# Sums of squares on TensorE, a new order of work around the second norm, and short products given whole arrays, in a one-layer vision tower

## The diff under test

1. TensorE adds the three channel blocks of the squares for all five tiles; GpSimd's additions are gone.
2. Around the second norm: VectorE scales the first sums of squares ahead of the last scan output; the residuals 0 and 1 go ahead of the low parts of the MLP's first weights; the first expert's low part moves behind residual 4, the second expert's behind the second half of turned rows; the low part of the MLP's second weights moves from VectorE (in the scan) to GpSimd (between the two factors). ScalarE makes the high parts of the MLP's first weights around the squares, and takes its tasks between the squares of the residual in another order.
3. Products with fewer rows than the others take whole operands: the last tile's turns have 128 rows in place of 64, the last group's products 108 in place of 36, the turned scores 72 in place of 16, the weights of expert 1 72 in place of 40. The rows past the end are zeros, or their columns are not read.

```diff
             def square_sum(k):
                 t0, m = TILES[k]
-                blocks = IC if t0 < ADDED else 1
-                if blocks == 1:
-                    pe.wait_ge(yz_sum, covering(k) - 3)
-                else:
-                    pe.wait_ge(yz_sq, covering(k))
-                for c in range(blocks):
+                pe.wait_ge(yz_sq, covering(k))
+                for c in range(IC):
...
 # GpSimd
+            g.memset(rows[:, NT - 1, :], 0.0).then_inc(past_short, 1)
+            g.memset(mix[:, FULL, 0:LAST], 0.0).then_inc(past_mix, 1)
...
-            squares_added(3)
             pool.wait_ge(ss3_base, 1)
             power(ss3, 0, 2)
-            squares_added(4)
-            squares_added(5)
             mlp_factors(0)
             pool.wait_ge(ss3_most, 1)
             pool.wait_ge(ss3_base, 2)
             power(ss3, 2, NT)
+            pool.wait_ge(m2_hi, 1)
+            g.tensor_tensor(m2[:, :, 1, :], w_m2[:, :, :], m2[:, :, 0, :].bitcast(F32), ALU.subtract)\
+                .then_inc(m2_lo, 1)
             mlp_factors(1)
 # ScalarE
+            mlp1_high(0)
+            for n in range(NG - 1):
+                output_square(n)
             a.preload_act_table_set("gelu_and_others")
-            for n in range(NG):
-                output_square(n)
+            output_square(NG - 1)
+            mlp1_high(1)
+            stream_squares(0)
             high1(0, 16)
-            stream_squares(0)
+            stream_squares(1)
             high1(1, 16)
-            stream_squares(1)
+            turn_high(2)
+            stream_squares(2)
+            stream_squares(3)
             high2(0, 16)
-            turn_high(2)
-            for k in range(2, NT):
-                stream_squares(k)
+            stream_squares(4)
 # VectorE
-                if n == 1:
-                    dve.wait_ge(m2_hi, 1)
-                    v.tensor_tensor(m2[:, :, 1, :], w_m2[:, :, :], m2[:, :, 0, :].bitcast(F32), ALU.subtract)\
-                        .then_inc(m2_lo, 1)
...
-            for n in range(NG):
+            for n in range(NG - 1):
                 scan_output(n)
             dve.wait_ge(ss3_sum, 1)
             v.tensor_scalar(ss3[:, 0:2], SUMS[:, 0:2, 0], 1.0 / INNER, EPS, ALU.mult, ALU.add)\
                 .then_inc(ss3_base, 1)
+            scan_output(NG - 1)
...
+            residual(0)
+            residual(1)
             mlp1_low_rest(0)
-            residual(0)
             mlp1_low_rest(1)
-            residual(1)
-            low1(0, w1_at(0))
...
             mlp_rows(0)
             residual(2)
+            turn_low(2)
             residual(3)
-            turn_low(2)
             residual(4)
-            low1(1, w1_at(1))
+            low1(0, w1_at(0))
...
             turn_low(3)
+            low1(1, w1_at(1))
 # TensorE
-                turn_to(toA[:, at:at + m], rows[0:m, k, 0:P], ident[0:m, 0:m])
-                return turn_to(toB[:, at:at + m], rows[0:m, k, P:D], ident[0:m, 0:m])
+                turn_to(toA[:, at:at + P], rows[:, k, 0:P], ident[:, :])
+                return turn_to(toB[:, at:at + P], rows[:, k, P:D], ident[:, :])
...
-                ins = mm(scan_pair(n, m, SEG[0], SEG[1]), da_after[0:m, n, 0:m], upto[0:m, 0:m],
+                ins = mm(scan_columns(n, m, SEG[0], SEG[1]), da_after[:, n, :], upto[:, 0:m],
...
-                ins = mm(scan_pair(n, m, G[0], G[1]), conv[:, B_, t0:t0 + m], conv[:, C_, t0:t0 + m],
+                ins = mm(scan_columns(n, m, G[0], G[1]), columns_b[:, t0:t0 + GROUP], conv[:, C_, t0:t0 + m],
...
-                    ins = mm(work(n)[:, c * m:(c + 1) * m], xt[0:m, n, c * P:(c + 1) * P],
-                             mix[0:m, n, 0:m], start=True, stop=True)
+                    ins = mm(work(n)[:, c * m:(c + 1) * m], xt[:, n, c * P:(c + 1) * P],
+                             mix[:, n, 0:m], start=True, stop=True)
...
-                ins = turn_to(bank[0][0:m, 2 * k * EXPERTS:2 * (k + 1) * EXPERTS], scoreT[:, t0:t0 + m],
-                              ident[0:2 * EXPERTS, 0:2 * EXPERTS])
+                ins = turn_to(bank[0][0:m, k * WHOLE:(k + 1) * WHOLE], score_rows[:, t0:t0 + m],
+                              ident[0:WHOLE, 0:WHOLE])
...
-                ins = turn_to(bk[0:EXPERTS, t0 - at:t0 - at + m], cw[0:m, k, :], ident[0:m, 0:m])
+                ins = turn_to(bk[0:EXPERTS, t0 - at:t0 - at + P], cw[:, k, :], ident[:, :])
...
-                    ins = mm(bk[:, 0:m], pick[:, :], cs[0:SPREAD, t0:t0 + m], start=True, stop=True)
+                    ins = mm(bk[:, 0:m], pick[:, :], cs[0:WHOLE, t0:t0 + m], start=True, stop=True)
```

More of the change, by code:

```diff
@@ L65 @@
 LAST_ORDER = [0, 1, 2, 4, 3]
-ADDED = 3 * P
 WIDE = 96
@@ L116 @@
 SPREAD = 32 + EXPERTS
-STACK = 64 + EXPERTS
+THIRD = 96
+STACK = THIRD + EXPERTS
+WHOLE = 72
 def build(nc, patches_a, patches_b, position, vectors, in_x, in_z, out_proj, mlp1, mlp2, first, second, b2,
@@ L132, in build @@
         WORK = bank[5:8]
-        TURN = [(bank[0][:, 0:256], bank[1][0:REST, 0:256]), (bank[0][:, 0:320], bank[2][0:REST, 0:320])] + \
-            2 * [(bank[0][:, 0:256], bank[1][0:REST, 0:256]), (bank[2][:, 0:320], bank[3][0:REST, 0:320])]
+        TURN = [(bank[0][:, 0:256], bank[1][0:REST, 0:256]), (bank[0][:, 0:384], bank[2][0:REST, 0:384])] + \
+            2 * [(bank[0][:, 0:256], bank[1][0:REST, 0:256]), (bank[2][:, 0:384], bank[3][0:REST, 0:384])]
         DT_COL = bank[4][:, 0:2 * NG].rearrange("p (g a) -> p g a", a=2)
@@ L143, in build, with scan_columns @@
         GATE_T = [(0, 512, bank[3]), (512, T, bank[4])]
+        def scan_columns(n, m, first_bank, second_bank):
+            return first_bank[0:GROUP, n * GROUP:n * GROUP + m] if n < 4 else \
+                second_bank[0:GROUP, (n - 4) * GROUP:(n - 4) * GROUP + m]
         def scan_pair(n, m, first_bank, second_bank):
@@ L238, in build @@
             "p (g c) -> p g c", g=NG)
-        scoreT = rows[0:2 * EXPERTS, :, :].rearrange("e k n -> e (k n)")[:, 0:T]
+        score_rows = rows[0:WHOLE, :, :].rearrange("e k n -> e (k n)")[:, 0:T]
+        scoreT = score_rows[0:2 * EXPERTS, :]
         cwT = res[0:EXPERTS, :, :].rearrange("e k n -> e (k n)")[:, 0:T]
@@ L244, in build @@
         cs = sb("cs", [STACK, T], F32R)
-        pick = sb("pick", [SPREAD, P], F32R)
-        picked = sb("picked", [SPREAD, P])
+        pick = sb("pick", [WHOLE, P], F32R)
+        picked = sb("picked", [WHOLE, P])
         gs = sb("gs", [P, NT, EXPERTS])
@@ L271, in build @@
         mask_ready = sem("mask_ready")
+        past_short, past_mix = sem("past_short"), sem("past_mix")
         pick_ready = sem("pick_ready")
@@ L296, in build @@
         y_done, yz_done = sem("y_done"), sem("yz_done")
-        yz_sq, yz_sum = sem("yz_sq"), sem("yz_sum")
+        yz_sq = sem("yz_sq")
         ss3_sum, ss3_most, ss3_base = sem("ss3_sum"), sem("ss3_most"), sem("ss3_base")
@@ L367, in _ @@
             sp.dma_start(b2_sb[32:SPREAD, :], b2).then_inc(ld_b2, 16)
-            sp.dma_start(b2_sb[64:STACK, :], b2).then_inc(ld_b2, 16)
+            sp.dma_start(b2_sb[THIRD:STACK, :], b2).then_inc(ld_b2, 16)
             for e in range(2):
@@ L517, in _ @@
                 .then_inc(m1_lo, 1)
[L519 to L525, removed]
             def mlp_factors(n):
@@ L548, in _ @@
             pool.wait_ge(b2_zeroed, 1)
-            for row in (0, 32, 64):
+            for row in (0, 32, THIRD):
                 g.tensor_scalar(b2s[row:row + EXPERTS, :], b2_sb[row:row + EXPERTS, :], 1.0, 0.0, ALU.mult,
@@ L552, in _ @@
             pool.wait_ge(b2_hi, 3)
-            g.tensor_tensor(b2s[64:STACK, :], b2_sb[64:STACK, :], b2s[64:STACK, :].bitcast(F32),
+            g.tensor_tensor(b2s[THIRD:STACK, :], b2_sb[THIRD:STACK, :], b2s[THIRD:STACK, :].bitcast(F32),
                             ALU.subtract).then_inc(b2_ready, 1)
@@ L561, in _ @@
             pool.wait_ge(cwT_hi, 1)
-            g.tensor_scalar(cs[64:STACK, :], cs[0:EXPERTS, :].bitcast(F32), 1.0, 0.0, ALU.mult, ALU.add)\
+            g.tensor_scalar(cs[THIRD:STACK, :], cs[0:EXPERTS, :].bitcast(F32), 1.0, 0.0, ALU.mult, ALU.add)\
                 .then_inc(cwT_again, 1)
@@ L592, in turn_high @@
                 t0, m = HALVES[n % 2]
-                srcA, srcB = TURN[n]
+                srcA, srcB = (src[:, 0:m] for src in TURN[n])
                 act.wait_ge(turned, n + 1)
@@ L690, in _ @@
                 take_gate(3 + n // 2)
-                if n < 4:
-                    act.wait_ge(ld_m1, 16)
-                    a.copy(m1_h[:, n // 2, :], w_m1[:, n // 2, :]).then_inc(m1_hi, 1)
             def output_square(n):
@@ L716, in high1, with mlp1_high @@
                     .then_inc(ex_hi, 1)
+            def mlp1_high(j):
+                act.wait_ge(ld_m1, 16)
+                a.copy(m1_h[:, j, :], w_m1[:, j, :]).then_inc(m1_hi, 1)
+            mlp1_high(0)
+            for n in range(NG - 1):
+                output_square(n)
             a.preload_act_table_set("gelu_and_others")
-            for n in range(NG):
```

(33 more changed lines are left out.)

## What the kernel has to compute

```python
h = embed(x)                              # 16 images x 36 patches = 576 rows of D = 192, plus positions
u = rmsnorm(layernorm(h), norm1_w)
z, xBC, dt = split(u @ in_proj_W)         # inner width 384, state 128, one head
xBC = silu(causal_dwconv(xBC, conv_w, conv_b))
y = ssd_scan(xs, dt, A, Bm, Cm) + xs * D  # a scan over the 36 rows of each image
y = rmsnorm(y * silu(z), ssm_norm_w)      # sum of squares over 384
res = layernorm(h) + y @ out_proj_W
m = rmsnorm(res, norm2_w)                 # sum of squares over 192: the second norm
h = h + gelu(m @ mlp_W1) @ mlp_W2         # 192 -> 768 -> 192
n = layernorm(h)
scores = n @ Wg                           # 8 experts, the two best, softmax of their scores
return h + sum_of_two(prob_e * (gelu(n @ W1[e] + b1[e]) @ W2[e] + b2[e]))
```

## Where the time went without the edit

| | |
|---|---|
| median of three executions | 144.82 us (144.48 to 144.85) |
| the profiled execution's own time | 144.52 us |
| its span in the profile | 142.8 us |
| PE busy, share of the span | 135.6 us, 95% |
| DVE busy | 105.6 us, 74% |
| ACT busy | 94.9 us, 66% |
| POOL busy | 40.9 us, 29% |
| mean granted TensorE clock | 0.997 |
| share of PE in the chain that ended last | 79% |

### Profiler output for the unedited kernel

One profiled execution on the slowest core, in us unless ns is written; L12 is line 12 of the kernel. 1 busy time (PEld: TensorE's weight loads), 2 busy tenths in 40 slices (PEclk: granted clock), 3 DMA queues, 4 the chain that ended last, 5 costly groups with the idle time before them and its releaser, 6 DMA issues.

```text
span 142.8 us, 2877 instructions
## 1 busy us (share of the span) xinstructions
PE 135.6 (95%) x959; PEld 126.2 (88%) x959; DVE 105.6 (74%) x299; ACT 94.9 (66%) x225; POOL 40.9 (29%) x73
## 2 busy tenths in 40 slices
PE   7999999989998889999999999999999999999990
PEld 2789889878998779997987899999999999999990
DVE  0057997967748379678947789999888778798763
ACT  3035898999967359095078959958979595959400
POOL 6542499997818528020110030000000000000000
PEclk9999999999999999999999999999999999999998
DMA  4999970000000000000000319487050605100012
GB/s 118 402 406 399 396 269 3 2 2 7 0 0 0 0 5 0 0 0 0 5 0 2 111 37 275 136 264 262 9 191 0 193 0 150 43 2 0 5 54 70
DMA packets 6029, 13.63 MB, mean 95 GB/s; under 512 B 672, under 2 KB 1784, under 8 KB 6016
## 3 DMA queue, kind: packets, MB, share of 16 engines
q1 hardware_dynamic: 6016, 13.47, 27.5%
HBM read 13.00 MB, written 0.46 MB: 94 GB/s over the span
## 4 chain that ended last, share of the span: by engine, by line
PE 79%; ACT 9%; DVE 4%; DMA 3%; POOL 2%; issue 1%; DVEq 0%
PE bank L1537 14%; PE bank L1272 8%; PE bank L1312 6%; PE bank L1539 6%; PE bank L1316 6%; PE bank L1313 6%; PE bank L1315 6%; PE bank L1314 6%; PE bank L1463 3%; DMA pt<-in_patches_a 3%; PE bank L1516 2%; ACT hid L639 2%; ACT hid_parts L741 2%; PE bank L1526 2%; PE bank L1446 2%; PE bank L1284 2%
## 5 line engine op out<-in xcount | busy, mean ns | idle before, releaser
L734 ACT ACTIVATE hid<-bank,w_e 128x256 f32<-128x256 f32 (+1 forms) x48 | 23.6, 502 | 10.3 <-PE bank L1316 9.0
L1537 PE MATMUL bank<-e,hid_parts 128*128 128x384 f32 x84 | 24.5, 358 | 0.0
L767 ACT CAST hid_parts<-hid 128x256 fp32r<-128x256 f32 (+1 forms) x48 | 19.7, 432 | 5.2 <-DVE hid L1142 5.1
L1539 PE MATMUL bank<-e,hid_parts 128*128 128x192 f32 x84 | 21.0, 250 | 0.0
L1142 DVE TENSOR_TENSOR hid<-hid,pt 128x256 f32<-128x256 f32 (+1 forms) x36 | 16.0, 455 | 6.0 <-ACT hid L734 5.9
L1151 DVE TENSOR_TENSOR hid_parts<-hid,hid_parts 128x256 fp32r<-128x256 f32 x48 | 19.5, 418 | 0.8 <-ACT hid_parts L767 0.7
L1539 PEld LDWEIGHTS bank<-e,hid_parts 128*128 128x128 f32 x84 | 16.0, 191 | 0.0
L1537 PEld LDWEIGHTS bank<-e,hid_parts 128*128 128x128 f32 x84 | 15.8, 188 | 0.0
L1312 PE MATMUL bank<-xa_h,e_h 128*128 128x256 f32 (+1 forms) x48 | 14.5, 302 | 0.0
L1315 PE MATMUL bank<-xc,e_h 128*128 128x256 f32 (+1 forms) x48 | 14.1, 294 | 0.0
L1313 PE MATMUL bank<-xa_l,e_h 128*128 128x256 f32 (+1 forms) x48 | 14.1, 294 | 0.0
(11 more groups left out here) (244 smaller groups left out, 362.7 us busy)
## 6 DMA issues: line engine op xcount, KB each, us to landing
w_e<-in_first SPq DMA_DIRECT2D x8, 385.5 KB, 4.0
w_e<-in_second SPq DMA_DIRECT2D x8, 288.0 KB, 2.8
pt<-gate_rows SPq DMA_DIRECT2D x6, 288.0 KB, 4.9
pt<-in_patches_a SPq DMA_DIRECT2D x3, 448.0 KB, 4.3
pt<-in_patches_b SPq DMA_DIRECT2D x2, 480.0 KB, 6.0
w_m<-in_mlp SPq DMA_DIRECT2D x1, 768.0 KB, 10.4
w_in<-in_in_x SPq DMA_DIRECT2D x1, 642.0 KB, 7.5
w_m<-in_mlp SPq DMA_DIRECT2D x1, 576.0 KB, 8.8
```

The lines of the kernel that those rows point to most:

```text
L734: a.activation(hid[:, chunk, t0:t0 + m], bk[:, 0:m], ACT.Gelu, bias=bias)\
L767: a.copy(hid_h[:, s * HC + c, t0:t0 + m], hid[:, s * HC + c, t0:t0 + m]).then_inc(hid_hi, 1)
L1537: mm(both, hid_h[:, chunk0 + c, t0:t0 + m], pair, start=start and c == 0, stop=False)
L1539: ins = mm(high, low, w[:, c, 0, :], start=False, stop=stop and c == chunks - 1)
```

## Measured

Change in run time: -1.2%.

The kernel after takes 142.75 us (median of four executions, 142.54 to 142.96), the kernel before, run beside it, 144.65 us: a ratio of 0.9875 with a 95% interval of 0.9858 to 0.9892. By that ratio it is 1.8 us less (1.9 by the two medians). The profiled execution took 142.96 us, and its span is 141.1 us in place of 142.8.

A forecast was written before the change was run, and what follows sets the result against it. Up to the MLP a chain through PE, GpSimd, VectorE and ScalarE was taken as the bound, afterwards nearly always PE. Gains of 0.6 and 1.7 us, together 2.3, took 144.82 to 142.5 us, range 141.2 to 144.0.

The forecast's parts named there:

- The sums end near 46.9 us: Sums of squares on PE: 18 parts in a row take about 2.2 us; some 0.4 of 0.92 us comes back.
- GpSimd makes both factors half a microsecond earlier: Second norm: GpSimd, free of additions, makes its factors earlier; MLP products start near 50.1 in place of 51.57 us.
- Not all of that stays: Before the first gelu: ScalarE must finish residual 4's squares, gelu about 51.9 against 52.44 us; 0.6 us counted.
- VectorE's subtraction leaves the scan for nothing: In the scan: moving VectorE's subtraction out gives nothing, because PE doesn't wait for it.
- Eight places with short products: Scan, turns, turned scores, expert weights, expert 1: 0.2 to 0.3 us per place, two hidden, 1.7 us counted.
- The 0.34 us ahead of the turned scores: Handover of a 320-column product, normally 0.15 us; read as about 0.2 us per change of the number of rows.
- It ends slower: New ScalarE and GpSimd order delays first gelu by 0.8 us, row changes cost nothing: about 145.6 us; slower 0.06.
- The sum of 2.3 us: Whole kernel: 0.6 us from the second-norm stretch plus 1.7 us from the short products, 144.82 to 142.5 us.

## Looking back

### Why the prediction was right in sum and wrong in its terms

The main cause of the 1.8 us is the new order around the second norm. With the new order and the sums of squares on TensorE alone, and every short product as before, the kernel takes 143.54 us against 144.79, 1.1 us by its ratio of 0.9923. The sums are not what gives it: with them back on GpSimd, in the new order, the time is 142.66 us and the gain stays whole. Of the order, one pair of tasks on VectorE carries a large part: with the split of the turned rows put back behind residual 3, and nothing else, the time rises to 143.59 us, 0.7 us of the 1.8 by the ratios. The other moves of the order were not undone one by one. The short products give the rest, some 0.7 us.

Point by point:

- *The sums end near 46.9 us, giving back 0.4 us of a 0.92 us wait.* They end at 46.62, but that is not what the time hangs on. With GpSimd's additions back in the new order the last sum ends at 46.10, the MLP starts at 50.36 against 50.26, and the time is 142.66 us: the move to TensorE is worth nothing there. What it would give in the old order was not tried; there the additions did stand in the way, since the second norm's first factor began at 46.93, right after the last addition (46.84), while the squares that it needs were done at 46.29.
- *GpSimd makes both factors half a microsecond earlier, and the MLP starts near 50.1.* It started at 50.26; the scaled rows came at 47.02 in place of 47.95 and residual 2 at 47.93 in place of 48.78. This step held, with the factors 0.9 us earlier. By the traces two changes of order lie behind it, though neither was tried alone: VectorE scales the first sums ahead of the last scan output, so that GpSimd's power begins at 42.30 in place of 43.31, and residual 1 goes ahead of the weights' low part, so that its squares end at 45.82 in place of 46.29.
- *Not all of that stays, since ScalarE must finish the squares of residual 4 before the first gelu; 0.6 us remains.* **This step failed.** The gelu came at 51.53, earlier than the 51.9 forecast, but PE never waited for it: the six products ran from 50.26 to 53.90 without a gap, and the lead of 1.3 us was still whole at the next turn (55.18 to 53.90). The discount took a wait that ScalarE had time for as one on the path. Without the short products the MLP's lead of 1.12 us became 1.1 us of the time.
- *VectorE's subtraction leaves the scan for nothing.* It held: the scan's products start at 37.18 before and 37.19 after. GpSimd now takes 2.63 us for it and ends at 50.47, before the last factor's squares are there at 51.72.
- *Eight places with short products at 0.2 to 0.3 us, six that count: 1.7 us.* **This step failed too.** Six such places make 1.2 to 1.8 us; the short products alone measured 144.01 us, 0.8 us less.
  - One reading was wrong. The 0.34 us ahead of the turned scores was taken for a change of rows. After, with 72 rows, it is still 0.34 us (74.74 to 75.08): the weight load behind it waits for ScalarE's copy of the scores. PEld's timeline, the kernel before and the kernel after:

```profile
76.67 0.35 PEld L1609 LDWEIGHTS bank<-ident,rows 16*128 16x128 f32 x5 [0.30 <-ACT rows L779]
```
```profile
75.08 0.36 PEld L1618 LDWEIGHTS bank<-ident,rows 72*128 72x128 f32 x5 [0.30 <-ACT rows L788]
```

  - The size was right where rows do change. Around the weights of expert 1, PE before and after:

```profile
84.48 0.27 PE L1528 MATMUL bank<-e,hid_parts 128*128 128x192 f32 x1
84.68 0.53 PE L1634 MATMUL bank<-cs,pick 40*128 40x256 f32 x2
85.14 0.36 PE L1526 MATMUL bank<-e,hid_parts 128*128 128x192 f32 x1
```
```profile
82.60 0.27 PE L1537 MATMUL bank<-e,hid_parts 128*128 128x192 f32 x1
82.71 0.45 PE L1643 MATMUL bank<-cs,pick 72*128 72x256 f32 x2
82.99 0.26 PE L1535 MATMUL bank<-e,hid_parts 128*128 128x192 f32 x1
```

  From the product ahead to the product behind it is 0.66 us with 40 rows and 0.39 us with 72. The Trainium skill, page "TensorEngine Tiling (Array Packing)", section "Key Properties", says that a change of the tiling mode drains TensorE. The trace agrees, with 0.20 us from one start to the next where it is 0.11 us with 72 rows. That the 40-row products run in another mode is a reading; no row names the mode. The same 0.20 us stands ahead of products with 36 rows (41.73 to 41.93, before) and 64 rows (55.51 to 55.71, before), where it is 0.12 us with 108 rows (41.74 to 41.86, after) and 0.11 us with 128 (54.22 to 54.33, after).
  - What counted were the early places. With all short products undone the time is 143.54 us, with only the three late ones undone (turned scores, expert weights, weights of expert 1) 142.77, so the 0.8 us comes from the others. Two of these show in the traces. From the first sums of squares, past the last group's scan products, to the output products TensorE takes 2.21 us before (40.51 to 42.72), 2.20 us with the new order but the short products as before, and 1.94 us after (40.53 to 42.47). From the turn of the MLP's second rows to the products down behind it, it takes 0.79 us before, 0.79 us with the short products as before, and 0.57 us after. PE with the short products as before, and the end of that stretch in the kernel after, where it starts at 53.90:

```profile
54.09 0.27 PE L1276 MATMUL bank<-ident,rows 128*128 128x128 f32 x1
...
54.88 0.45 PE L1525 MATMUL bank<-m,hid_parts 128*128 128x384 f32 x1
```
```profile
54.47 0.42 PE L1546 MATMUL bank<-m,hid_parts 128*128 128x384 f32 x1
```

  - At the gate a saved 0.2 us went into a longer wait: the turn ahead of it is shorter, but the gate's first product then stands 0.42 us for VectorE's split, where before it stood 0.18 us.
  - What was saved late was not on the path. With the three late places undone the time is 142.77 us, the same as with them (142.75). Expert 1's products down need casts that hang on a chain over ScalarE and VectorE, and expert 2's fourth product waits for the gelu behind it. The chain of waits, after (start, length, what):

```profile
80.33 0.57 ACT res L803 x2
...
80.97 0.68 ACT cs L806
...
81.68 0.75 DVE cs L1206
...
82.46 0.78 DVE e_l L1040
...
83.69 0.42 DVE hid L1151
...
84.13 1.07 ACT hid_parts L776 x3
85.20 0.57 ACT e L712
85.78 1.08 ACT hid_parts L776 x3
86.85 0.38 ACT hid L743
...
87.28 0.41 PE bank L1322
```

  It starts at ScalarE's gelus and its copy of the expert weights, which come 1.6 us earlier only because the gate does, so the 0.6 us that TensorE gained beyond that went into a wait of 0.41 us and a shorter slack.
- *It ends slower if the casts and the long subtraction delay the first gelu.* They did not: it came 0.91 us earlier.

The sum of 2.3 us came near 1.8 us by luck, because the errors had opposite signs: 0.6 forecast for the order where 1.1 was measured, and 1.7 for the short products where 0.8 was.

### What to carry to other kernels

In a chain over four engines, look for a task on an in-order engine that waits for a late product while the task the next stage needs is already possible behind it; swapping that one pair was worth 0.7 of 1.8 us here. Before an idle gap on TensorE is priced as a cost of the array, look at the weight load's own row for a releaser. And a saving on the busiest engine counts only as far as the next place where another engine's chain, fed from an earlier point, sets the pace: follow the lead from mark to mark, and see where it shrinks.

### What the runs showed of the hardware

GpSimd's additions of the squares take very different times for the same shape. Before, GpSimd's timeline:
```profile
44.25 0.41 POOL L524 TENSOR_TENSOR w_in<-w_in 128x108 f32<-128x108 f32 x1
44.74 0.72 POOL L525 TENSOR_TENSOR w_in<-w_in 128x108 f32<-128x108 f32 x1
45.42 1.08 POOL L524 TENSOR_TENSOR w_in<-w_in 128x36 f32<-128x36 f32 x1
46.58 0.26 POOL L525 TENSOR_TENSOR w_in<-w_in 128x36 f32<-128x36 f32 x1
```
The addition of 36 columns took 1.08 us while VectorE ran a subtraction of two 768-column operands (45.44 to 46.39), and 0.27 us in the new order with the additions put back (44.11 to 44.38), where VectorE ran a residual beside it, which reads one of its two tensors from PSUM. In the rows above, an addition of 108 columns took 0.72 us beside a subtraction of two 384-column operands (44.64 to 45.19), and 0.41 us without it. The Trainium skill, page "GPSIMD Engine Reference", section "1. Specifications", says that GpSimd shares its SBUF interfaces with VectorE and contends with VectorE instructions that have two SBUF inputs. These rows agree. So, by these rows, the old order slowed the additions that it then waited for.
